# The layernorm behind the decay retrieval, made inside the retrieval

## The chip, the cores and the metric

One core of one Trainium2 chip runs the whole program, a model of eight blocks in fp32, in one launch. The metric is the device time of one execution in microseconds (us); less is better. Times of several runs are given as their median.

## The reference

Activations `h` are 32 batches of 141 tokens with 128 channels. The change lies at one seam, between the attention and the feed-forward block of layer 2:

```python
def _layernorm(x, axis=-1, eps=1e-05):
    m = jnp.mean(x, axis=axis, keepdims=True)
    v = jnp.var(x, axis=axis, keepdims=True)
    return (x - m) / jnp.sqrt(v + eps)

# _L2_attn_ref: 4 heads of 32
q, k = _l2norm(x @ shared_q_w), _l2norm(x @ shared_k_w)
v = x @ v_w                                   # v_w = basis @ v_coeffs.T
scores = q k^T * decay ** (distance - 1) * (later tokens only)
return (scores @ v) @ o_w.T * out_scale

h = h + _L2_attn_ref(_layernorm(h), ...)
h = h + _L2_ffn_ref(_layernorm(h), ...)       # this second layernorm is the one concerned
```

`_L2_ffn_ref` starts with a convolution over tokens and three projections.

## The kernel before, in words

`core.h` holds `h` in SBUF with channels on the 128 partitions and the 32 x 141 tokens along the free axis. `core.normed` holds the layernorm's output, each batch padded to 142 columns. The unit of most work is a pair of batches, 282 columns; there are 16 pairs. The program is a sequence of blocks. In each block every engine has a hand-written list of instructions in a fixed order, engines wait for each other by semaphores, and all engines meet in a barrier at the end of a block. Here the sequence is: `unit_heads` (projections, unit lengths), `decay_retrieval`, `layernorm("f2_ln")`, `project_heads` and then the sparse attention.

**decay_retrieval (L1728 to L1831).** TensorE's order is: `score(b+1)`, `fill()`, `retrieve(b)`, and after every even b `product(b//2-1)`.
- `score` (L1767): 16 matmul passes of 32 rows, the keys' products with the queries of one batch into `s_ps`, in two halves of two heads. Each half waits until VectorE has weighed that half of the batch before.
- `fill` (L1792): two products of the identity with itself into `idle_ps`, four passes of 128 columns. Nobody reads them.
- `retrieve` (L1780): the weighed scores times the values into `o_ps`, one of two banks by pair.
- `product` (L1788): the output weights times the retrieved pair, into `y_ps`; an fp32 matmul is two passes in the trace (x2).

ScalarE moves each pair from `o_ps` to `got` (L1810). VectorE multiplies each half of the scores by the decay (`weigh`, L1820) and, after every odd b from 3 on, adds `y_ps` to `core.h` (`add`, L1825). GpSimd and SyncE have no work in this block.

**layernorm (L291 to L441).** Four units of four pairs. For each pair TensorE centres `h` with one product (L330, matrix `core.centre`, identity less 1/128). The squares are made by ScalarE (L391) for even pairs, by GpSimd (L379) for odd ones; the centred values move to SBUF by ScalarE (L392) and VectorE (L411). The variances of the four pairs of a unit go to four groups of 32 rows of one bank (L339). ScalarE takes the root (L396), VectorE the reciprocal (L415), once a unit. TensorE spreads the reciprocal of pair k, from row group k, over all partitions (L349: `first_row`, 32 rows, four pairs in four row groups at once), and VectorE multiplies (L425) into `core.normed`. In the last two units and at the end stand identity products (L355), four or eight at a time. ScalarE loads the root's table at the start (L398); GpSimd clears the padding columns (L373).

**project_heads** starts with a scaling of the convolution's middle tap on VectorE (L539), the taps on ScalarE and VectorE (L511, L532, L535), and then products of full height (L497, L498, L503).

Of the kernel before, what the change touches and what calls it, by code (L numbers as in the profile page):

```python
# [1727 lines left out]
def decay_retrieval(nc, core):  # L1728
# [6 lines left out]
    with ExitStack() as ctx:  # L1735
# [15 lines left out]
        y_ps = ps("y", [P, 512])  # L1751
        idle_ps = ps("idle", [P, 512])
        s_made, weight_made, got_made, got_sb, y_made, h_made = (
            sem(n) for n in ("s_made", "weight_made", "got_made", "got_sb", "y_made", "h_made"))

        with nc.Block() as block:
            @block.tensor
            def _(pe):
# [24 lines left out]

                def product(j):
                    pe.wait_ge(got_sb, j + 1)
                    if j:
                        pe.wait_ge(h_made, j)
                    pe.matmul(y_ps[:, 0:N], o_w[:], got[j % 2][:], start=True, stop=True).then_inc(y_made, 1)  # L1788

                def fill():  # L1790
                    for n in range(2):
                        pe.matmul(idle_ps[:, n * P:(n + 1) * P], core.w["ident"][:], core.w["ident"][:], start=True, stop=True)  # L1792
# [9 lines left out]
                product(PAIRS - 1)  # L1802

            @block.scalar
            def _(act):
                for j in range(PAIRS):
# [3 lines left out]
                    act.activation(got[j % 2][:], o_ps[j % 2][:, 0:N], ACT.Copy).then_inc(got_sb, 1)  # L1810

            @block.vector
            def _(ve):
# [8 lines left out]
                def add(j):  # L1822
                    ve.wait_ge(y_made, j + 1)
                    h_j = core.h[:, j * N:(j + 1) * N]
                    ve.tensor_tensor(h_j, h_j, y_ps[:, 0:N], ALU.add).then_inc(h_made, 1)  # L1825
# [380 lines left out]
def build(nc, dram, shapes, out, stop=8):  # L2206

    with ExitStack() as ctx:
# [57 lines left out]
        decay_retrieval(nc, core)  # L2266
        layernorm(nc, core, "f2_ln", padded_out, gaps=padded[:, :, SEQ:])
# [91 lines left out]
```

## Time and profile before

| | |
|---|---|
| median of 3 runs | 2077.3 us (2076.55 to 2077.47) |
| the profiled execution | 2077.88 us, of which its span 2076.1 us |
| mean granted TensorE clock over the span | 0.927 |
| TensorE matmul (PE) | 1648.1 us busy, 79% of the span |
| VectorE (DVE) | 1561.1 us, 75% |
| ScalarE (ACT) | 1358.1 us, 65% |
| GpSimd (POOL) | 624.2 us, 30% |

PE is the matmul part of TensorE, PEld its weight loads, which run beside matmuls; SP is SyncE. A form such as `32x282 f32` gives partitions by elements of the moving operand, and `32*128` in front of it the rows and columns of the array that are used. In a timeline, rows of one kind that follow each other are merged: the first number is the start of the first, the second the time from there to the end of the last, and the bracket is the idle time of the engine before it with what ended it. A matmul's busy time contains its way through the array, so the distance of starts tells the pace, not the busy time. PEclk is the granted clock as a share of full speed (1.00 is 2.4 GHz, 0.50 is 1.2 GHz).

### The profile page before, as it was taken

What the parts mean: (1) busy time and instruction counts of PE and PEld (TensorE: products, weight loads), DVE (VectorE), ACT (ScalarE), POOL (GpSimd) and SP (SyncE); (2) the same over time, 40 slices, a digit from 0 to 9 for tenths busy, and PEclk for the clock granted to TensorE, in tenths of its full rate; (3) what the DMA queues carried; (4) which work ended last, traced back from release to release, by engine and by line L of the source; (5) the groups of instructions that cost most, each with busy time, mean ns of one, the idle gap of its engine ahead of it and who ended that gap; (6) DMA issues with size and microseconds to landing.
All of it is one profiled execution on the core that took longest, in us unless ns stands there. A gap on an engine that the chain in (4) does not pass through costs nothing. (4 is left out here: it accounts for less than half of the span.)

```text
span 2076.1 us, 42572 instructions
## 1 busy us (share of the span) xinstructions
PE 1648.1 (79%) x15116; PEld 1160.8 (56%) x15116; DVE 1561.1 (75%) x4036; ACT 1358.1 (65%) x3313; POOL 624.2 (30%) x948
## 2 busy tenths in 40 slices
PE   4799998997666666666668798877777799999996
PEld 1488884444632222333325465666666578888874
DVE  4656666876779889898884756899999555655556
ACT  2258874444049999999995212499999466666643
POOL 2135554553320000000001301276666333333322
PEclk8899999998788988888889999999999899999998
DMA  5000002010000000000000000000000000000001
GB/s 160 5 9 16 14 10 102 31 31 1 1 6 1 1 1 1 1 1 1 1 1 1 1 2 1 6 10 10 10 11 9 1 1 1 1 2 1 1 1 46
DMA packets 29011, 26.68 MB, mean 13 GB/s; under 512 B 11170, under 2 KB 23120, under 8 KB 28672
## 3 DMA queue, kind: packets, MB, share of 16 engines
q1 hardware_dynamic: 27360, 22.26, 3.6%
q8 instruction: 122, 2.00, 0.4%
q0 software_dynamic: 864, 1.43, 0.3%
q14 instruction: 89, 0.73, 0.1%
q10 hardware_dynamic: 576, 0.26, 0.0%
HBM read 16.96 MB, written 2.34 MB: 9 GB/s over the span
## 5 line engine op out<-in xcount | busy, mean ns | idle before, releaser
L1508 ACT ACTIVATE f_value<-f_at 128x9024 f32<-128x9024 int16 x62 | 472.2, 7711 | 1.8 <-DVE f_at L1538 1.8
L1488 PE MATMUL f_sum_ps<-f_value,f_cols 128*32 128x282 f32 x4096 | 312.6, 467 | 179.5 <-ACT f_value L1508 170.2
L1488 PEld LDWEIGHTS f_sum_ps<-f_value,f_cols 128*32 128x32 f32 x4096 | 146.5, 126 | 345.0 <-ACT f_value L1508 184.9
L373 POOL MEMSET normed<- 128x32 f32 (+2 forms) x5 | 0.7, 148 | 603.6 <-POOLq L69 507.5
L1526 DVE TENSOR_SCALAR f_angle<-normed,w_a_wq,w_a_wk 128x2256 int16<-128x2256 f32 x128 | 180.1, 1449 | 0.7 <-PEq L319 0.7
L820 PE MATMUL f_s_ps<-f_k_all,f_qbd 128*128 128x141 f32 x576 | 97.1, 307 | 76.2 <-ACT f_prob L904 72.5
L2026 ACT ACTIVATE a_prob<-a_s_ps,a_negmax 128x141 f32<-128x141 f32 x288 | 105.5, 376 | 76.0 <-DVE a_negmax L2061 75.2
L1904 POOL TENSOR_TENSOR a_prob<-a_prob,a_rinv 128x384 f32<-128x384 f32 x96 | 79.6, 830 | 243.3 <-DVE a_rinv L2073 243.3
L820 PEld LDWEIGHTS f_s_ps<-f_k_all,f_qbd 128*128 128x128 f32 x576 | 77.9, 197 | 98.6 <-ACT f_prob L904 62.8
L1534 DVE TENSOR_SCALAR f_at<-f_angle 128x4512 int16<-128x4512 int16 x64 | 85.5, 1335 | 39.2 <-ACT f_value L1508 38.1
L2081 DVE COPY a_pt_rest<-a_rest_ps 13x128 f32<-13x128 f32 x288 | 81.2, 282 | 39.7 <-PE a_rest_ps L1962 35.7
L624 POOL TENSOR_TENSOR a_prob<-a_prob,a_rinv 128x423 f32<-128x423 f32 x96 | 85.4, 890 | 82.5 <-DVE a_rinv L709 82.4
L805 POOL TENSOR_TENSOR f_prob<-f_prob,f_left 128x423 f32<-128x423 f32 x96 | 98.9, 1030 | 36.0 <-DVE f_left L931 27.9
L694 ACT ACTIVATE a_prob<-a_s_ps,a_negmax 128x141 f32<-128x141 f32 x288 | 104.3, 376 | 0.0
L808 POOL TENSOR_TENSOR f_prob<-f_prob,f_rinv 128x423 f32<-128x423 f32 x96 | 85.4, 890 | 53.0 <-DVE f_rinv L938 52.9
L1944 PEld LDWEIGHTS a_s_ps<-normed,a_y 128*128 128x128 f32 x576 | 80.6, 192 | 35.6 <-issue 19.1
L871 ACT ACTIVATE f_pt<-f_pt_ps 71x384 f32<-71x384 f32 x192 | 93.3, 486 | 7.5 <-PE f_pt_ps L830 7.5
L644 PE MATMUL a_s_ps<-a_k_all,a_qbd 128*128 128x141 f32 x576 | 92.5, 298 | 5.6 <-POOL a_vs L617 4.0
L2073 DVE RECIPROCAL a_rinv<-a_rsum 128x3 f32<-128x3 f32 x96 | 16.9, 176 | 101.2 <-ACT a_prob L2026 101.2
L904 ACT ACTIVATE f_prob<-f_s_ps,f_negmax 128x141 f32<-128x141 f32 x288 | 88.2, 378 | 4.7 <-ACT f_negmax L898 0.4
L1944 PE MATMUL a_s_ps<-normed,a_y 128*128 128x141 f32 x576 | 89.0, 291 | 2.2 <-ACT a_prob L2026 2.2
L644 PEld LDWEIGHTS a_s_ps<-a_k_all,a_qbd 128*128 128x128 f32 x576 | 76.7, 194 | 19.1 <-issue 14.1
(399 smaller groups left out, 4422.9 us busy)
## 6 DMA issues: line engine op xcount, KB each, us to landing
m_w<-in_m_w SPq DMA_DIRECT2D x16, 256.0 KB, 2.9
m_share<-expert_share SPq DMA_DIRECT2D x8, 512.0 KB, 9.1
f_qbd<-f_q_all SPq DMA_DIRECT2D x256, 8.8 KB, 1.8
a_qbd<-a_q_all SPq DMA_DIRECT2D x128, 17.6 KB, 1.9
out_h<-h SPq DMA_DIRECT2D x4, 564.0 KB, 2.8
tok_x<-in_x SPq DMA_DIRECT2D x4, 512.0 KB, 13.0
h<-in_txt POOLq DMA_DIRECT2D x1, 1232.0 KB, 12.3
w_f_we<-in_f_we SPq DMA_DIRECT2D x1, 1024.0 KB
```

Source lines behind the costliest of these rows:

```text
L644: mm = pe.matmul(scores(d)[:, t], qbd[b // 2 % 2][:, b % 2, r0:r0 + P], k_all[:, b * SEQ:(b + 1) * SEQ], start=True, stop=True)
L694: a = act.activation(prob[d % 5][:, t, 0:SEQ], scores(d)[:, t], ACT.Exp, bias=negmax[d % 3][:, t:t + 1], accum_out=rsum[d % 3][:, t:t + 1])
L805: pool.tensor_tensor(pr, pr, left[m % 3][:], ALU.mult).then_inc(mask_made, 1)
L820: mm = pe.matmul(scores(d)[:, t], qbd[b % 2][:, r0:r0 + P], k_all[:, b * SEQ:(b + 1) * SEQ], start=True, stop=True)
L871: act.activation(pt[b % 2][:, f, g * GROUP:(g + 1) * GROUP], pt_ps[n % 3][0:HALF, 0:GROUP], ACT.Copy, scale=1.0 / FLAG).then_inc(pt_sb, 1)
L904: a = act.activation(prob[d % 4][:, t, 0:SEQ], scores(d)[:, t], ACT.Exp, bias=negmax[d % 3][:, t:t + 1])
L1488: mm = pe.matmul(sum_ps[j % 2][q][32 * p:32 * (p + 1), 0:N], cols[:, j, r, cs], value[k % 2][:, 2 * (1 - cs) + i, t0:t0 + N], start=(r == ...
L1508: act.activation(value[k % 2][:], at[k % 2][:], ACT.Sin, bias=-math.pi, scale=STEP).then_inc(value_made, 2)
L1526: ve.tensor_scalar(angle[:, i], core.normed[:, c * T:(c + 1) * T], scale[:, n:n + 1], shift[:, n:n + 1], ALU.mult, ALU.add).then_inc(angle ...
L1534: ve.tensor_scalar(at[s][:, 0:2], angle[:], LUT - 1, None, ALU.bitwise_and).then_inc(sin_at_made, 1)
L1944: mm = pe.matmul(scores(d)[:, t], y[b % 2][:, r0:r0 + P], x_of(b), start=True, stop=True)
L2026: a = act.activation(prob[d % 4][:, t], scores(d)[:, t], ACT.Exp, bias=negmax[d % 3][:, t:t + 1], accum_out=rsum[d % 3][:, t:t + 1])
```

## The change

The call of `layernorm("f2_ln", ...)` is gone, and `decay_retrieval` is given where to write. From batch 4 on, `fill()` is replaced by the centring product of a pair (even b) or its variance product (odd b); for b < 4 it stays. ScalarE squares and moves each centred pair. The variance of pair j lands in rows 8j to 8j+7 of one bank, all pairs accumulating into it with a sliding window of a matrix that is 1/128 in 8 columns (`mean_rows`). After the last pair come one root and one reciprocal over all 128 rows; TensorE then spreads pair j from the group of 32 rows in which it lies (`pick`, one-hot at row 8(j mod 4) of the group) into one of four banks, and VectorE multiplies. `product` writes back into `o_ps` in place of `y_ps`, so `retrieve` waits for the addition (`h_made`) where it waited for the move (`got_sb`).

```diff
@@ decay_retrieval
-        y_ps = ps("y", [P, 512])
-        idle_ps = ps("idle", [P, 512])
+        cent_ps = ps("cent", [P, 512])
+        var_ps = ps("var", [P, 512])
+        ROWS, SPREAD = P // PAIRS, 4
...
+        mean_rows = sb("mean_rows", [P, 2 * P - ROWS])
+        pick = sb("pick", [P, SPREAD, P])
...
                 def retrieve(b):
                     j, c = b // 2, b % 2
                     pe.wait_ge(weight_made, 2 * (b + 1))
                     if j >= 2:
-                        pe.wait_ge(got_sb, j - 1)
+                        pe.wait_ge(h_made, j - 1)
...
                 def product(j):
                     pe.wait_ge(got_sb, j + 1)
+                    pe.matmul(o_ps[j % 2][:, 0:N], o_w[:], got[j % 2][:], start=True, stop=True).then_inc(y_made, 1)
+
+                def centre(j):
+                    pe.wait_ge(h_made, j + 1)
                     if j:
-                        pe.wait_ge(h_made, j)
-                    pe.matmul(y_ps[:, 0:N], o_w[:], got[j % 2][:], start=True, stop=True).then_inc(y_made, 1)
+                        pe.wait_ge(cent_sb, j)
+                    pe.matmul(cent_ps[:, 0:N], core.centre[:], core.h[:, j * N:(j + 1) * N], start=True, stop=True).then_inc(cent_made, 1)
+
+                def variance(j):
+                    if j == 0:
+                        pe.wait_ge(rows_set, 1)
+                    pe.wait_ge(sq_made, j + 1)
+                    at = P - ROWS * (j + 1)
+                    pe.matmul(var_ps[:, 0:N], mean_rows[:, at:at + P], sq[j % 2][:], start=(j == 0), stop=(j == PAIRS - 1)).then_inc(var_made, 1)
+
+                def spread(j):
+                    if j >= SPREAD:
+                        pe.wait_ge(normed_made, j - SPREAD + 1)
+                    rows = slice(32 * (j // SPREAD), 32 * (j // SPREAD + 1))
+                    pe.matmul(s_ps[:, j % SPREAD, 0:N], pick[rows, j % SPREAD], std[rows, :], start=True, stop=True).then_inc(spread_made, 1)
...
-                    fill()
+                    if b < 4:
+                        fill()
+                    elif b % 2 == 0:
+                        centre(b // 2 - 2)
+                    else:
+                        variance(b // 2 - 2)
                     retrieve(b)
                     if b and b % 2 == 0:
                         product(b // 2 - 1)
                 product(PAIRS - 1)
+                for j in range(PAIRS - 2, PAIRS):
+                    centre(j)
+                    variance(j)
+                pe.wait_ge(pick_made, 1)
+                pe.wait_ge(inv_made, 1)
+                for j in range(PAIRS):
+                    spread(j)
+
+            @block.gpsimd
+            def _(pool):
+                pool.memset(mean_rows[:], 0.0).then_inc(cleared, 1)
+                pool.wait_ge(cleared, 1)
+                pool.memset(mean_rows[:, P - ROWS:P], 1.0 / P).then_inc(rows_set, 1)
+                pool.memset(gaps, 0.0)
 
             @block.scalar
             def _(act):
+                def leave_centred(j):
+                    act.wait_ge(cent_made, j + 1)
+                    if j >= 2:
+                        act.wait_ge(var_made, j - 1)
+                    act.activation(sq[j % 2][:], cent_ps[:, 0:N], ACT.Square).then_inc(sq_made, 1)
+                    act.activation(cent[:, j], cent_ps[:, 0:N], ACT.Copy).then_inc(cent_sb, 1)
+
+                act.activation(first[:], core.eps[:], ACT.Sqrt)
                 for j in range(PAIRS):
                     act.wait_ge(got_made, 2 * (j + 1))
                     if j >= 2:
                         act.wait_ge(y_made, j - 1)
                     act.activation(got[j % 2][:], o_ps[j % 2][:, 0:N], ACT.Copy).then_inc(got_sb, 1)
+                    if j:
+                        leave_centred(j - 1)
+                leave_centred(PAIRS - 1)
+                act.wait_ge(var_made, PAIRS)
+                act.activation(std[:], var_ps[:, 0:N], ACT.Sqrt, bias=core.eps[:, 0:1]).then_inc(std_made, 1)
...
+                def normalise(j):
+                    ve.wait_ge(spread_made, j + 1)
+                    ve.wait_ge(cent_sb, j + 1)
...
+                    for out, cols in pieces(j):
+                        op = ve.tensor_tensor(out, x[:, :, cols], r[:, :, cols], ALU.mult)
+                    op.then_inc(normed_made, 1)
 
                 for b in range(BATCH):
                     weigh(b)
+                    if b == 1:
+                        ve.tensor_reduce(row[:], core.w["ident"][:].rearrange("p (g i e) -> p e i g", g=4, i=SPREAD)[:, 0], AX.X, ALU.add).then_inc(row_made, 1)
+                        ve.wait_ge(row_made, 1)
+                        ve.tensor_copy(pick[:], row[:].unsqueeze(2).broadcast_to([P, SPREAD, P])).then_inc(pick_made, 1)
                     if b >= 3 and b % 2:
                         add(b // 2 - 1)
                 add(PAIRS - 1)
+                ve.wait_ge(std_made, 1)
+                ve.reciprocal(std[:], std[:]).then_inc(inv_made, 1)
+                for j in range(PAIRS):
+                    normalise(j)
@@ build
-        decay_retrieval(nc, core)
-        layernorm(nc, core, "f2_ln", padded_out, gaps=padded[:, :, SEQ:])
+        decay_retrieval(nc, core, padded_out, padded[:, :, SEQ:])
```

## Rows read from the trace of the kernel before

**Rows 1.** Busy us by stretch: PE, PEld, DVE, ACT, POOL, PEclk, DMA share, GB/s.

```profile
1202.00:1271.50 69.50, 67.59 (x1184) 48.30 (x1184) 42.42 (x80) 6.51 (x16) 0.00 (x0) 1.00 0.01 2
1271.50:1296.70 25.20, 21.66 (x128) 13.30 (x128) 16.65 (x28) 8.43 (x22) 5.37 (x9) 0.86 0.00 1
1296.70:1331.00 34.30, 29.45 (x192) 25.46 (x192) 29.67 (x49) 14.22 (x25) 3.01 (x6) 1.00 0.02 5
```

**Rows 2.** The timeline, one pair of the retrieval: start, us, engine, line, operation, tiles.

```profile
1230.04 0.74 PE L1788 MATMUL a_y_ps<-a_got,a_o_w 128*128 128x282 f32 x2
...
1230.71 0.62 PE L1767 MATMUL a_s_ps<-a_qk_all 32*71 32x71 f32 x16
...
1231.26 0.71 PE L1792 MATMUL a_idle_ps<-w_ident 128*128 128x128 f32 x4
...
1231.90 0.57 PE L1780 MATMUL a_o_ps<-a_weight,a_v_all 71*32 71x141 f32 x16
...
1232.40 0.77 PE L1767 MATMUL a_s_ps<-a_qk_all 32*71 32x71 f32 x16
...
1234.24 0.74 PE L1788 MATMUL a_y_ps<-a_got,a_o_w 128*128 128x282 f32 x2
```

**Rows 3.** The timeline, the end of the retrieval.

```profile
1270.04 0.74 PE L1788 MATMUL a_y_ps<-a_got,a_o_w 128*128 128x282 f32 x2 [0.53 <-ACT a_got L1810]
1270.82 0.45 DVE L1825 TENSOR_TENSOR h<-h,a_y_ps 128x282 f32<-128x282 f32 x1 [1.76 <-PE a_y_ps L1788]
```

**Rows 4.** The timeline, the layernorm's end and the projection's first matmul.

```profile
1284.96 0.76 PE L349 MATMUL f_ln_rstd_ps<-f_ln_std,first_row 32*128 32x282 f32 x8 [0.56 <-DVE f_ln_std L415]
...
1285.78 1.52 DVE L425 TENSOR_TENSOR normed<-f_ln_cent,f_ln_rstd_ps 128x282 f32<-128x282 f32 x4 [0.23 <-PE f_ln_rstd_ps L349]
...
1293.21 1.30 PE L349 MATMUL f_ln_rstd_ps<-f_ln_std,first_row 32*128 32x282 f32 x8
...
1294.59 1.52 DVE L425 TENSOR_TENSOR normed<-f_ln_cent,f_ln_rstd_ps 128x282 f32<-128x282 f32 x4 [1.72 <-PE f_ln_rstd_ps L349]
...
1296.79 0.15 DVE L539 TENSOR_SCALAR f2p_middle<-w_f_pos_w 128x1 f32<-128x1 f32 x1 [0.68 <-PEq L319]
...
1299.65 0.71 PE L497 MATMUL f2p_q_ps<-f2p_xc,w_f_wq 128*128 128x282 f32 x2 [3.17 <-DVE f2p_xc L535]
```

**Rows 5.** Groups by line, 1271.5 to 1296.7: count, busy us, mean ns, idle before.

```profile
L415 DVE RECIPROCAL f_ln_std<-f_ln_std 128x282 f32<-128x282 f32 x4 | 7.5, 1898 | 0.2 <-ACT f_ln_std L396 0.2
...
L391 ACT ACTIVATE f_ln_sq<-f_ln_cent_ps 128x282 f32<-128x282 f32 x8 | 3.2, 406 | 5.5 <-PE f_ln_cent_ps L330 5.5
...
L396 ACT ACTIVATE f_ln_std<-f_ln_var_ps,eps 128x282 f32<-128x282 f32 x4 | 2.0, 501 | 2.4 <-PE f_ln_var_ps L339 2.4
```

**Rows 6.** The timeline of TensorE alone: products on groups of 32 rows.

```profile
1101.85 1.13 PE L1473 MATMUL f_y_ps<-f_sums,f_proj 32*128 32x282 f32 x16
1102.80 0.65 PE L1473 MATMUL f_sum_ps<-w_wp_w,f_proj 32*128 32x282 f32 x8
```

**Rows 7.** Busy time and granted clock (PEclk) by stretch, around two falls.

```profile
1198.00:1202.00 4.00, 3.70 (x18) 3.44 (x18) 1.82 (x4) 0.00 (x0) 0.00 (x0) 0.50 0.00 0
1202.00:1204.00 2.00, 1.33 (x28) 0.90 (x30) 1.12 (x3) 0.00 (x0) 0.00 (x0) 0.95 0.04 8
1284.00:1288.00 4.00, 1.89 (x19) 0.55 (x17) 3.77 (x8) 1.54 (x4) 1.27 (x2) 0.94 0.00 0
1288.00:1294.00 6.00, 6.00 (x32) 4.54 (x32) 4.43 (x6) 0.00 (x0) 0.00 (x0) 0.50 0.01 3
1294.00:1296.00 2.00, 2.00 (x22) 1.56 (x15) 1.42 (x4) 0.00 (x0) 0.00 (x0) 0.91 0.00 0
1298.00:1300.00 2.00, 0.35 (x2) 0.33 (x3) 1.96 (x3) 1.53 (x3) 0.86 (x1) 1.00 0.00 0
```

**Rows 8.** The timeline of VectorE alone, behind the second weighing.

```profile
1206.23 1.10 DVE L1820 TENSOR_TENSOR a_weight<-a_s_ps,a_decay 71x424 f32<-71x424 f32 x2 [1.14 <-PE a_s_ps L1767]
```

**Rows 9.** Groups by line, 1296.7 to 1331: a copy of 512 elements.

```profile
L548 DVE COPY f_v_all<-f2p_v_ps 71x512 f32<-71x512 f32 x16 | 10.9, 683 | 1.4 <-PE f2p_v_ps L503 1.4
```

More of the change, by code:

```diff
@@ L1750, in decay_retrieval @@
         o_ps = [ps(f"o{s}", [P, 512]) for s in range(2)]
-        y_ps = ps("y", [P, 512])
-        idle_ps = ps("idle", [P, 512])
+        cent_ps = ps("cent", [P, 512])
+        var_ps = ps("var", [P, 512])
+        ROWS, SPREAD = P // PAIRS, 4
+        cent = sb("cent", [P, PAIRS, N])
+        sq = [sb(f"sq{s}", [P, N]) for s in range(2)]
+        std = sb("std", [P, N])
+        first = sb("first", [P, 1])
+        mean_rows = sb("mean_rows", [P, 2 * P - ROWS])
+        row = sb("row", [P, SPREAD])
+        pick = sb("pick", [P, SPREAD, P])
         s_made, weight_made, got_made, got_sb, y_made, h_made = (
             sem(n) for n in ("s_made", "weight_made", "got_made", "got_sb", "y_made", "h_made"))
+        cleared, rows_set, row_made, pick_made = (sem(n) for n in ("cleared", "rows_set", "row_made", "pick_made"))
+        cent_made, sq_made, cent_sb, var_made, std_made, inv_made, spread_made, normed_made = (
+            sem(n) for n in ("cent_made", "sq_made", "cent_sb", "var_made", "std_made", "inv_made", "spread_made", "normed_made"))
         with nc.Block() as block:
@@ L1785, in product @@
                     pe.wait_ge(got_sb, j + 1)
+                    pe.matmul(o_ps[j % 2][:, 0:N], o_w[:], got[j % 2][:], start=True, stop=True).then_inc(y_made, 1)
+                def centre(j):
+                    pe.wait_ge(h_made, j + 1)
                     if j:
[L1787 to L1788 removed]
+                        pe.wait_ge(cent_sb, j)
[11 more added lines that the diff above has]
+                    pe.matmul(s_ps[:, j % SPREAD, 0:N], pick[rows, j % SPREAD], std[rows, :], start=True, stop=True).then_inc(spread_made, 1)
                 def fill():
                     for n in range(2):
[L1792 removed]
+                        pe.matmul(cent_ps[:, n * P:(n + 1) * P], core.w["ident"][:], core.w["ident"][:], start=True, stop=True)
                 score(0)
@@ L1824, in add @@
                     h_j = core.h[:, j * N:(j + 1) * N]
-                    ve.tensor_tensor(h_j, h_j, y_ps[:, 0:N], ALU.add).then_inc(h_made, 1)
+                    ve.tensor_tensor(h_j, h_j, o_ps[j % 2][:, 0:N], ALU.add).then_inc(h_made, 1)
+                def normalise(j):
+                    ve.wait_ge(spread_made, j + 1)
+                    ve.wait_ge(cent_sb, j + 1)
+                    x = cent[:, j].rearrange("p (b n) -> p b n", n=SEQ)
+                    r = s_ps[:, j % SPREAD, 0:N].rearrange("p (b n) -> p b n", n=SEQ)
+                    for out, cols in pieces(j):
+                        op = ve.tensor_tensor(out, x[:, :, cols], r[:, :, cols], ALU.mult)
+                    op.then_inc(normed_made, 1)
                 for b in range(BATCH):
                     weigh(b)
+                    if b == 1:
+                        ve.tensor_reduce(row[:], core.w["ident"][:].rearrange("p (g i e) -> p e i g", g=4, i=SPREAD)[:, 0], AX.X, ALU.add).then_inc(row_made, 1)
+                        ve.wait_ge(row_made, 1)
+                        ve.tensor_copy(pick[:], row[:].unsqueeze(2).broadcast_to([P, SPREAD, P])).then_inc(pick_made, 1)
                     if b >= 3 and b % 2:
```

2 lines of the change are left out of this document (1 added, 1 removed).

## The prediction

> **What bounds the kernel now.** I read the page's engine shares first (in the table above): no engine is full over the span, so the answer lies in the stages. The busy time by stretch comes next [rows 1]. The retrieval (1202.0 to 1271.5) holds TensorE at 67.6 of 69.5 us, at the full clock (2.4 GHz). The layernorm behind it (1271.5 to 1296.7) has no full engine: TensorE 21.7 of 25.2 us, part of that idle products and part at a granted mean of 0.86, VectorE 16.7, ScalarE 8.4. The projection behind it is full of TensorE and VectorE work again, at clock 1.00. Then the timeline. One pair of batches in the retrieval lasts 4.20 us, from product to product (1230.04 to 1234.24) [rows 2]: product 0.67, score 0.55, identity products 0.64, retrieve 0.50, score 0.70, identity products 0.64, retrieve 0.50. The second score is longer because its second half waits for VectorE's weighing. So the identity products hold 1.28 us of TensorE in each pair and nobody reads them: useful work of the same length can stand there for nothing.
>
> **What goes.** From the start of the last product (1270.04) [rows 3] to the end of the last multiply of the layernorm (1294.59 + 1.52 = 1296.11) [rows 4] are 26.07 us. In them 16 centring products, 16 squares, four roots and four reciprocals of 1.90 us (7.5 us together) [rows 5] are made, four pairs at a time.
>
> **What comes into the retrieval.** From b = 4 on each identity slot holds a centring product (even b) or a variance product (odd b). Each is two passes of 282 columns with 128 x 128 weights, the shape of L1788, whose slot is 0.67 us [rows 2]; the slot of L1792 is 0.64. That is 0.03 us more in each of 28 slots. In the odd slot it is hidden, as the score behind it waits 0.15 us for VectorE anyway. 14 even slots are left: 0.4 us. The bounds are 0 and 28 x 0.03 = 0.8. The waits: centring of pair j stands behind a score that waited for a weighing that VectorE issues after the addition it needs, so it adds none. The variance comes one slot later; in between lie retrieve, product and score (0.50 + 0.67 + 0.55 = 1.7 us), while the square takes 0.41 [rows 5]. Queued behind the square on ScalarE is the move of the next pair (L1810), not due for over 2 us. ScalarE gets 0.8 us more in 4.2, having had 0.41 (6.51 us over 16 moves) [rows 1], so the cover is wide. If it were gone, TensorE would stand in its bound stage. Taking o_ps for the product in place of y_ps costs nothing: the new wait of retrieve for h_made is met by the weighing it waits for already.
>
> VectorE makes `pick` once behind weigh(1): a reduction of 16 elements to 4 and a copy of 512 elements, whose nearest row is L548 with 0.68 us [rows 9]. Twice that row, 1.4 us, bounds both together. VectorE has a hole of 1.14 us there [rows 8], which hides them but for 0.3 at the most; I take 0.1, between 0 and 0.3. GpSimd's three memsets lie in a stage where it has nothing, ScalarE's table load ahead of its first move. SyncE's queue is untouched, and no DMA moves.
>
> **The new end.** From the last product on everything is a chain, worked out from the same start, 1270.04:
> - product(15) 0.74 [rows 3], centre(14) right behind it, two passes of 0.24: 1271.26;
> - square of pair 14, 0.41 and 0.04 for the signal: 1271.71;
> - variance(14), 0.05 for the signal and 0.74 as L1788: 0.79, then centre(15) behind it 0.48: 1272.98;
> - square 0.45, variance(15) 0.79: 1274.22;
> - one root over all, 0.50 [rows 5] and 0.04: 1274.76;
> - one reciprocal, 0.05 and 1.92: 1276.73. Its shape is that of one of the old four, so 5.7 us of VectorE go;
> - spread(0) till VectorE starts: 0.06, and 0.82 as from L349 (1284.96) to L425 (1285.78) [rows 4]: 1277.6;
> - 15 more spreads. Here the new code is worse than the old: formerly four spreads went to four groups of 32 rows at once, and a unit of four took as long as one. Now four spreads in a row use the same 32 rows and stand behind one another. The rows of L1473 [rows 6] have 16 passes in four row groups: 1101.85 to 1102.80 is 0.95 us for four passes of each group, 0.24 a pass. So a spread is 0.475, longer than the multiply it feeds (0.38 each when four run on), and TensorE sets the pace: 15 x 0.475 = 7.1, less one pass of 0.24 at each of three changes of group: 6.4;
> - the last multiply 0.45: 1284.45.
>
> That is 14.4 us in place of 26.07, 11.7 less. The way from there into the next stage (1296.11 to 1296.79) stays. With 0.4 and 0.1 lost before, **11.2 us** are gained at a full clock.
>
> **The clock.** It takes part of this back. Granted clock [rows 7]: from 1284 to 1288 matmuls were busy 1.89 of 4 us, and it fell, to 0.50 (1.2 GHz) from 1288 on. It came back in 1294 to 1296, TensorE having been full for 6 us; earlier it came back by 1202 to 1204, after 3.70 of 4 us of work from 1198 on. In the new chain TensorE does almost nothing from variance(15)'s end until spread(0), 2.6 us, and nothing in the wait before it, and no identity products stand there. I take it that the spreads start at 1.2 GHz for 4 us: at half speed a cost of 2.0 us. The bounds are 0 and all of the spreads, 15 x 0.475 = 7.1. That half speed nearly doubles such spreads is seen at L349: 0.76 us at 1284.96, 1.30 at 1293.21 [rows 4].
>
> The second place is behind the stage. The old one ends with identity products; the new ends with the last spread, and the projection's first matmul comes 2.86 us after the stage's start (1296.79 to 1299.65) [rows 4]. With the last multiply and the barrier between, that is 4.2 us of standing. The projection, full of TensorE at 1.00 now [rows 1], then begins at 1.2 GHz for some 4 us: 2.0 us more, bounds 0 and 3.4 (half of 6.8 us, which is how long the low stretch lasted by the means of its three rows, 0.94, 0.50 and 0.91).
>
> **Sum:** 11.2 - 2.0 - 2.0 = 7.2 us. The profiled execution took 2077.88 us (span 2076.1 and 1.8 around it), 0.6 above the median of 2077.3. Against its own time this gives 2070.7, against the median 2070.1.
>
> **Rivals.**
> - The clock stays up in both places, because the stretches of standing are short: 11.2 us, 2066.1. For it: at 1298 to 1300, with matmuls busy 0.35 of 2 us, it was still 1.00 [rows 7]. Against it: in both holes TensorE stands longer in one piece than it did ahead of 1288. Chance 0.08.
> - Spreads in one row group don't lift the clock, or both low stretches are at their bounds: 11.2 - 7.1 - 3.4 = 0.7 us, 2076.6; a middle case, about 2073.5. For it: only 32 of 128 rows work. Against it: nothing in the rows ties the clock to rows used. Chance 0.06.
> - The load is exposed between passes in one row group. What a load costs when nothing hides it is at most the slot of L1788 less its two passes, 0.67 - 0.48 = 0.19 us [rows 2]; on 30 passes 5.7, so 1.5 us are gained, 2075.8. Against it speak [rows 6], where four passes of each group run on at 0.24. For it: there four groups take turns, so the load has neighbours to hide behind. Chance 0.04. The rule of the Trainium skill cited above (TensorE: Matmul & The Clock Gate) would do this.
> - Slower than before: the centring or variance product waits in its slot, for the addition or for the square behind ScalarE's queue, and TensorE stands in its full stage. From 0.26 us a slot, 28 x 0.26 = 7.2, it eats the gain; at 0.5 it is 14 us, less 7.2: 2084.1. For it: the loop has no slack on TensorE. Against it: the distances above (1.7 us against 0.45). Chance 0.03.
>
> **The numbers.** The forecast, with the clock lost in both places, has 0.79. What a measurement of this kernel can tell from no change is about 0.2%, 4.2 us. Faster by more holds for the forecast, for the kept clock and for a part of the others, 0.88; within it 0.09; slower 0.03. The range reaches from 2066.6 (the clock kept almost throughout) to 2073.4 (both low stretches of double length, 3.4 us each at most, and some of the loop's bound).
>
> **What would show it.** In the retrieval the pair stays at 4.2 to 4.3 us with L1792 gone from b = 4 on; no wait of TensorE for ScalarE or for h in it. One reciprocal of 1.9 us. Spreads 0.475 us apart at full clock, 0.95 at half, multiplies at the same pace. Granted clock 0.50 at the start of the spreads and of the projection. From the last product's start to the last multiply's end 14.4 us and about 2 for the clock. Wrong would be: a pair above 4.4 us, multiplies 0.38 apart, or TensorE at 1.00 through the projection's first 4 us.

## The result, and the profile after

| | before | after |
|---|---|---|
| median | 2077.09 us of 8 runs (2075.62 to 2078.9) | 2070.15 us of 8 runs (2068.92 to 2071.1) |
| profiled execution, its span | 2077.88, 2076.1 | 2070.84, 2069.1 |
| mean granted clock over the span | 0.927 | 0.926 |

The ratio is 0.9966, with a 95% interval of 0.9956 to 0.9976: 6.9 us faster. The forecast was 2070.1. That the two agree so closely is partly chance, as the table of stretches below shows. It was read from the timelines of the two profiled executions; the forecast is the prediction's.

| stretch, us | before | after | difference | forecast |
|---|---|---|---|---|
| start of the span to the first score of the retrieval | 1201.99 | 1201.47 | -0.52 | 0 |
| first score to last product | 68.05 | 68.50 | +0.45 | +0.5 |
| last product to the end of the last multiply | 26.07 | 18.45 | -7.62 | -11.7 + 2.0 |
| to the stage's start (L539) | 0.68 | 0.32 | -0.36 | 0 |
| to the projection's first product (L497) | 2.87 | 2.86 | 0 | 0 |
| to its last product (L503) | 29.18 | 31.94 | +2.76 | +2.0 |
| to the first score of the sparse attention | 3.90 | 3.88 | 0 | 0 |
| to the end of the span | 743.4 | 741.6 | -1.7 | 0 |
| sum | | | -7.0 | -7.2 |

The change's own stretches give -4.8 us. The other -2.2 lie where both kernels do the same work. First comes busy time by stretch (PE, PEld, DVE, ACT, POOL, PEclk, DMA share, GB/s), in the kernel after; the lines answer to [rows 1].

```profile
1202.00:1271.50 69.50, 67.99 (x1121) 41.61 (x1114) 42.95 (x82) 17.54 (x47) 0.00 (x0) 1.00 0.01 2
1271.50:1288.70 17.20, 13.12 (x38) 8.96 (x38) 8.53 (x17) 1.63 (x5) 0.00 (x1) 0.65 0.00 1
1288.70:1327.00 38.30, 32.21 (x192) 27.43 (x192) 29.76 (x49) 14.22 (x25) 4.29 (x9) 0.89 0.02 4
```

ScalarE's work in the retrieval has gone from 6.5 to 17.5 us and the clock is still 1.00. The new end has a mean clock of 0.65, and the projection, 1.00 before, is at 0.89. The same view in shorter stretches says where the clock was low:

```profile
1272.00:1276.00 4.00, 1.64 (x6) 0.67 (x4) 1.29 (x1) 1.20 (x3) 0.00 (x0) 1.00 0.00 0
1276.00:1278.00 2.00, 1.23 (x3) 0.99 (x4) 0.62 (x1) 0.00 (x0) 0.00 (x0) 0.69 0.03 8
1278.00:1288.00 10.00, 9.93 (x31) 7.01 (x29) 6.20 (x16) 0.00 (x0) 0.00 (x0) 0.50 0.00 0
1288.00:1291.00 3.00, 0.00 (x0) 0.00 (x0) 1.72 (x4) 2.03 (x4) 2.11 (x3) 0.50 0.00 0
1291.00:1297.00 6.00, 5.39 (x16) 4.38 (x17) 3.17 (x5) 1.02 (x2) 0.00 (x0) 0.50 0.02 4
1297.00:1299.00 2.00, 2.00 (x13) 1.60 (x12) 1.22 (x3) 1.24 (x2) 0.00 (x0) 0.94 0.07 16
```

It is one low stretch, not two with a recovery between: from 1276.7, the start of the spreads, through all of them and on to 1297.2, some 20.5 us. In the stretch ahead of it matmuls were busy 1.64 of 4 us. The spreads kept TensorE full for 9.93 of 10 us and the clock did not come back.

The timeline of one pair in the retrieval, which answers to [rows 2]:

```profile
1229.27 0.41 ACT L1859 ACTIVATE a_sq<-a_cent_ps 128x282 f32<-128x282 f32 x1 [0.90 <-PE a_cent_ps L1805]
...
1229.66 0.74 PE L1799 MATMUL a_o_ps<-a_got,a_o_w 128*128 128x282 f32 x2
...
1230.33 0.62 PE L1780 MATMUL a_s_ps<-a_qk_all 32*71 32x71 f32 x16
...
1230.88 0.74 PE L1812 MATMUL a_var_ps<-a_sq,a_mean_rows 128*128 128x282 f32 x2
...
1232.71 0.74 PE L1805 MATMUL a_cent_ps<-h,centre 128*128 128x282 f32 x2
...
1233.89 0.74 PE L1799 MATMUL a_o_ps<-a_got,a_o_w 128*128 128x282 f32 x2
```

A pair lasts 4.23 us (1229.66 to 1233.89), where it lasted 4.20. The variance product at 1230.88 uses the square that ended at 1229.68, so it had been ready for 1.2 us. In the view of waits from 1205 to 1268 the two products wait for no tile, only for their own issue (us in total, times, longest):

```profile
PEld a_cent_ps L1805 <- issue: 2.6, 14, 0.2
PEld a_var_ps L1812 <- issue: 2.4, 13, 0.2
```

The timeline of the end, which answers to [rows 3, 4]:

```profile
1269.97 0.74 PE L1799 MATMUL a_o_ps<-a_got,a_o_w 128*128 128x282 f32 x2 [0.53 <-ACT a_got L1867]
...
1273.40 0.74 PE L1812 MATMUL a_var_ps<-a_sq,a_mean_rows 128*128 128x282 f32 x2 [0.50 <-ACT a_sq L1859]
1274.18 0.50 ACT L1872 ACTIVATE a_std<-a_var_ps,eps 128x282 f32<-128x282 f32 x1 [0.54 <-PE a_var_ps L1812]
1274.71 1.92 DVE L1908 RECIPROCAL a_std<-a_std 128x282 f32<-128x282 f32 x1 [3.51 <-ACT a_std L1872]
...
1276.77 11.16 PE L1818 MATMUL a_s_ps<-a_std,a_pick 32*128 32x282 f32 x32 [2.63 <-DVE a_std L1908]
1278.08 0.45 DVE L1895 TENSOR_TENSOR normed<-a_cent,a_s_ps 128x282 f32<-128x282 f32 x1 [1.46 <-PE a_s_ps L1818]
1279.02 0.45 DVE L1895 TENSOR_TENSOR normed<-a_cent,a_s_ps 128x282 f32<-128x282 f32 x1 [0.49 <-PE a_s_ps L1818]
...
1280.90 1.56 DVE L1895 TENSOR_TENSOR normed<-a_cent,a_s_ps 128x282 f32<-128x282 f32 x4 [0.49 <-PE a_s_ps L1818]
...
1282.95 0.81 DVE L1895 TENSOR_TENSOR normed<-a_cent,a_s_ps 128x282 f32<-128x282 f32 x2 [0.49 <-PE a_s_ps L1818]
...
1285.92 1.56 DVE L1895 TENSOR_TENSOR normed<-a_cent,a_s_ps 128x282 f32<-128x282 f32 x4 [0.49 <-PE a_s_ps L1818]
1287.97 0.45 DVE L1895 TENSOR_TENSOR normed<-a_cent,a_s_ps 128x282 f32<-128x282 f32 x1 [0.49 <-PE a_s_ps L1818]
...
1288.74 0.15 DVE L539 TENSOR_SCALAR f2p_middle<-w_f_pos_w 128x1 f32<-128x1 f32 x1 [0.32 <-PEq L1769]
...
1291.61 1.28 PE L497 MATMUL f2p_q_ps<-f2p_xc,w_f_wq 128*128 128x282 f32 x2 [3.67 <-DVE f2p_xc L535]
```

Up to the reciprocal's end (1276.63) the chain is 6.66 us, 6.69 by the forecast. Behind it stand 1.45 to the first multiply (forecast 0.87), 9.89 for the other 15 (forecast 6.4 and 2.0) and 0.45. Multiplies are 0.94 us apart, which is a spread at 1.2 GHz, except where the spreads go to the next 32 rows: there four run on (1280.90), two (1282.95) and four again (1285.92). So TensorE sets the pace, and at half speed.

### The profile page after: what moved, and what is told of

It is laid out like the page before. It is cut to its first block and busy times, and to the rows that moved or that the text cites. A ratio compares the mean times of both kernels' runs of the same rounds, so it can differ in the third digit from the quotient of the medians.

```text
span 2069.1 us, 42284 instructions
## 1 busy us (share of the span) xinstructions
PE 1639.4 (79%) x14972; PEld 1150.3 (56%) x14972; DVE 1553.8 (75%) x4027; ACT 1363.1 (66%) x3326; POOL 619.4 (30%) x942
```

## The experiments

**The theory** after this result: the gain at full clock is about 11 us, and the clock takes back the rest; it falls in the hole under the root and the reciprocal, and passes on 32 rows do not bring it back. **Rivals**: the order of the spreads (one row group at a time) costs the time, whatever the clock; a length of time must pass, whatever TensorE does; the retrieval would be faster or slower with other work in the slots. The table gives the stretches as above, and the low stretches of the granted clock that touch the time from the retrieval's end to the projection's; the difference is the median's from that of the kernel before, run beside it (2077.09 us for the change, 2076.32, 2076.7 or 2076.65 for the others). A ratio is not made from the two medians, but their quotient lies within its interval each time.

| kernel | loop | end | to stage | to first product | projection | low clock, us | difference |
|---|---|---|---|---|---|---|---|
| before | 68.05 | 26.07 | 0.68 | 2.87 | 29.18 | 1287.5-1294.4 | |
| after | 68.50 | 18.45 | 0.32 | 2.86 | 31.94 | 1276.7-1297.2 | -6.9 |
| e1_turns | 68.53 | 15.18 | 0.32 | 2.87 | 31.88 | 1276.2-1293.3 | -10.0 |
| e2_ahead | 68.50 | 16.19 | 0.32 | 2.86 | 31.36 | 1280.0-1293.7 | -3.1 |
| e3_behind | 68.53 | 18.45 | 2.24 | 3.81 | 29.11 | 1276.7-1293.8 | -6.3 |
| e5_order | 68.54 | 12.88 | 2.24 | 3.22 | 29.10 | 1278.4-1285.2 | -9.8 |
| e6_fill_too | 74.79 | 17.91 | 0.32 | 2.86 | 30.81 | 1281.6-1298.7 | +0.3 |
| e7_full_height | 68.53 | 15.12 | 0.32 | 2.87 | 31.90 | 1286.3-1293.1 | -11.1 |
| e8_full_only | 68.51 | 16.80 | 0.32 | 2.86 | 30.85 | 1276.9-1280.3, 1290.5-1293.9 | -7.4 |
| e9_full_all | 68.49 | 14.22 | 0.32 | 2.87 | 29.18 | none | -15.8 |
| e10_changed_again | 68.53 | 18.45 | 0.32 | 2.87 | 31.94 | 1274.6-1295.1 | -6.8 |
| b1_no_loop_fill | 84.59 | 27.55 | 0.69 | 2.86 | 29.18 | 1185.5-1291.3, 1305.0-1311.8 | +18.1 |
| b2_no_ln_idle | 68.23 | 25.15 | 0.32 | 2.86 | 30.63 | 1288.2-1301.8 | +0.5 |

**e1_turns: the spreads take turns over the four row groups.**

```diff
-                def spread(j):
+                def spread(i):
...
-                    rows = slice(32 * (j // SPREAD), 32 * (j // SPREAD + 1))
-                    pe.matmul(s_ps[:, j % SPREAD, 0:N], pick[rows, j % SPREAD], std[rows, :], start=True, stop=True).then_inc(spread_made, 1)
+                    rows = slice(32 * (i % SPREAD), 32 * (i % SPREAD + 1))
+                    pe.matmul(s_ps[:, i % SPREAD, 0:N], pick[rows, i // SPREAD], std[rows, :], start=True, stop=True).then_inc(spread_made, 1)
...
-                def normalise(j):
+                def normalise(i):
+                    j = SPREAD * (i % SPREAD) + i // SPREAD
...
```

> The spreads take turns over the four groups of 32 rows (pair order 0, 4, 8, 12, 1, ...), everything else as in the changed kernel, where the 15 steps from the first multiply to the last took 9.9 us at 1.2 GHz. Theory (spreads of one row group stand behind one another and set the pace): now VectorE sets it, 0.38 us a multiply, 5.7 us for the 15 steps even at 1.2 GHz, so 4.2 us less than the changed kernel, about 2066.0. Rival (the multiplies are late for another reason, such as the clock alone or the signal from TensorE to VectorE for each pair): the steps stay near 0.66 us and the time within 1 us of 2070.2.

2066.32 us (2064.93 to 2068.0), ratio 0.9954 (0.9941 to 0.9967). VectorE's timeline:

```profile
1277.53 1.52 DVE L1896 TENSOR_TENSOR normed<-a_cent,a_s_ps 128x282 f32<-128x282 f32 x4 [1.46 <-PE a_s_ps L1818]
1279.38 1.53 DVE L1896 TENSOR_TENSOR normed<-a_cent,a_s_ps 128x282 f32<-128x282 f32 x4 [0.32 <-PE a_s_ps L1818]
1281.22 1.52 DVE L1896 TENSOR_TENSOR normed<-a_cent,a_s_ps 128x282 f32<-128x282 f32 x4 [0.32 <-PE a_s_ps L1818]
1283.07 1.53 DVE L1896 TENSOR_TENSOR normed<-a_cent,a_s_ps 128x282 f32<-128x282 f32 x4 [0.32 <-PE a_s_ps L1818]
```

Four spreads at once are a unit of 1.85 us, and VectorE works 1.52 of it. The end is 3.27 us shorter at the same low clock. So the order had a price of its own, 3.3 us at 1.2 GHz. The expectation had 4.2, with VectorE setting the pace: 5.7 us for the 15 steps. They took 6.62, as VectorE still waits 0.32 us for TensorE ahead of each four. The clock stayed low here too, with four passes of 32 rows side by side.

**e2_ahead: TensorE gets something to do under the root and the reciprocal.**

```diff
+                for _ in range(10):
+                    pe.matmul(o_ps[0][:, N:N + P], core.w["ident"][:], core.w["ident"][:], start=True, stop=True)
                 pe.wait_ge(pick_made, 1)
                 pe.wait_ge(inv_made, 1)
```

> Ten identity products (20 passes) stand between the last variance product and the first spread, where TensorE waited 2.6 us for the root and the reciprocal. Theory (the clock fell because TensorE stood there): the granted clock is 1.00 through the spreads, passes of one row group are 0.24 us apart, and the 15 steps take 5.7 to 6.6 us instead of 9.9: 3.5 to 4.2 us less, about 2066.3. Rival A (a weight load is not hidden in the same row group at full clock): passes 0.34 apart or more, 15 steps 8 us. Rival B (the fall has another cause): clock 0.50 at the spreads as before, and the identity products at half speed delay the first spread by up to 2 us: 2070 to 2072.

2073.25 us (2068.22 to 2079.11), ratio 0.9982 (0.9973 to 0.9991). Busy time by stretch, then VectorE's timeline:

```profile
1276.00:1280.00 4.00, 3.60 (x20) 2.70 (x19) 3.03 (x8) 0.00 (x0) 0.00 (x0) 1.00 0.00 0
1280.00:1286.00 6.00, 5.56 (x17) 3.64 (x14) 4.01 (x10) 0.00 (x0) 0.00 (x0) 0.50 0.00 0
```

```profile
1277.40 3.78 DVE L1897 TENSOR_TENSOR normed<-a_cent,a_s_ps 128x282 f32<-128x282 f32 x9 [0.89 <-PE a_s_ps L1818]
1281.67 0.45 DVE L1897 TENSOR_TENSOR normed<-a_cent,a_s_ps 128x282 f32<-128x282 f32 x1 [0.49 <-PE a_s_ps L1818]
1282.61 0.45 DVE L1897 TENSOR_TENSOR normed<-a_cent,a_s_ps 128x282 f32<-128x282 f32 x1 [0.49 <-PE a_s_ps L1818]
```

The spreads start at 2.4 GHz, and at 1280.0 the clock falls in the midst of them, with matmuls busy 3.60 of the 4 us before. So the hole made the fall earlier but it is not needed for it, and the expectation of 1.00 through all spreads missed. The first nine multiplies tell the price at full clock: eight steps in 3.33 us. Three of them, up to the fourth multiply at 1278.82, are 0.475 each. The other five take 1.90 together, 0.38 each, which is VectorE's own pace: the next row group's spreads had run ahead. The forecast's arithmetic, 8 x 0.475 less 0.24 at each of two changes, gives the same 3.32 by another way. The end is 2.3 us shorter, but the total is worse than that of the change. From the first sparse score to the end of the span this kernel takes 747.0 us against 741.6, with the clock low from 1331.2 to 1348.3 for one thing. The edit reaches no work there; why the clock is low for longer there stays open.

**e3_behind: something to do at both sides of the stage's border.**

```diff
                 for j in range(PAIRS):
                     spread(j)
+                for _ in range(5):
+                    pe.matmul(o_ps[0][:, N:N + P], core.w["ident"][:], core.w["ident"][:], start=True, stop=True)
@@ project_heads
+                    for _ in range(10):
+                        pe.matmul(q_ps[0][:, N:N + P], W["ident"][:], W["ident"][:], start=True, stop=True)
```

> Five identity products behind the last spread, and ten at the head of the projection, where TensorE waited 2.9 us for the convolution. Theory: the projection runs at 1.00 from its first product on; it took 2.75 us longer than before from first to last product in the changed kernel, so 2.7 us less, 2067.5, if the clock is up again when the fills start. Rival: the clock is still at 0.50 from the spreads, ten products take 4.4 us instead of 2.2 and delay the first real product by 1.5 us; then it recovers earlier in the projection, and the sum is within 1.5 us of 2070.2.

2070.05 us (2067.53 to 2079.75), ratio 0.9977 (0.9964 to 0.999). TensorE's timeline:

```profile
1287.84 2.50 PE L1848 MATMUL a_o_ps<-w_ident 128*128 128x128 f32 x10
1290.64 3.97 PE L488 MATMUL f2p_q_ps<-w_ident 128*128 128x128 f32 x20 [0.30 <-PEq L1771]
1294.45 0.64 PE L499 MATMUL f2p_q_ps<-f2p_xc,w_f_wq 128*128 128x282 f32 x2
```

The projection now runs at full clock and is 2.83 us shorter, so this is what the low clock cost it. But the five products stand at half speed between the last spread and the barrier (+1.92), and the ten delay the first product (+0.95). Nothing is left of the 2.8 us, and the expected 2067.5 did not come: the clock was still at 0.50 when these products started.

**e5_order: e1, e2 and e3 together, and centre(14) ahead of product(15).**

```diff
+                centre(PAIRS - 2)
                 product(PAIRS - 1)
-                for j in range(PAIRS - 2, PAIRS):
-                    centre(j)
-                    variance(j)
+                variance(PAIRS - 2)
+                centre(PAIRS - 1)
+                variance(PAIRS - 1)
```

> All three (turns, products ahead, products behind), and the centring product of pair 14 moved ahead of the last output product. Theory: 15 steps of 0.38 us = 5.7 us at clock 1.00, projection at 1.00, the chain in front of the root shorter by 0.8 us: 4.2 + 2.7 + 0.8 + 0.5 (first spread at full clock) = 8.2 us less than the changed kernel, 2062.0. Rival (the gains overlap, since the clock is lost only once for both places): 5 us less, 2065.

2066.55 us (2064.73 to 2068.59), ratio 0.9958 (0.9945 to 0.997). The end is 12.88 us, the shortest of all, and the projection is at full clock, but the products behind the spreads, at a clock that had fallen at 1278.4, still cost 1.92 and 0.36. The expectation was 2062.0. The median is no better than e1's, though the five stretches of the table are 2.8 us shorter together: from the first sparse score on, the profiled execution takes 743.4 us, and that of e1 741.5.

**e6_fill_too: two identity products more ahead of 14 centring products in the retrieval.** It tests whether the slots of the retrieval have room.

```diff
                 def centre(j):
...
+                    if j < PAIRS - 2:
+                        fill()
```

> The changed kernel with two identity products (four passes of 0.11) put back in front of each of the 14 centring products in the loop. Theory (TensorE is the bound of the loop, and the change pays because it uses slots that were there): 14 x 0.44 = 6.2 us more, loop 74.7 us instead of 68.5, 2076.4. Rival (VectorE's weighing is late as often): less than 3 us more.

2076.97 us (2075.0 to 2085.34), ratio 1.0006 (0.999 to 1.0022). The loop is 6.29 us longer, 0.45 for each of the 14: there is no room, TensorE bounds it. Had the products of the layernorm not taken the place of others, the retrieval would have become longer by them.

**b1_no_loop_fill: the kernel before without `fill()` in the retrieval.** It asks what the replaced products did.

```diff
                     if b + 1 < BATCH:
                         score(b + 1)
-                    fill()
                     retrieve(b)
```

> The kernel before, without the identity products of the retrieval loop. Theory (the slots were free only in so far as something had to fill them): TensorE's own work in a pair is 4.20 - 1.28 = 2.9 us, VectorE has 2.65 us plus its waits, so a pair takes about 3.3 us and the loop 54 instead of 68; if the clock holds, 2063, and the change's gain at the end could be had beside it only by paying for the slots. Rival (the products kept the clock up): it falls to 0.50 in the loop, a pair takes 4.5 to 5.5 us, and the kernel is slower, 2085 or more.

2094.82 us (2093.04 to 2098.08), ratio 1.0074 (1.0048 to 1.0099): slower, though 1.28 us of work a pair are gone. Busy time by stretch, and TensorE's timeline:

```profile
1202.00:1285.00 83.00, 82.35 (x1042) 51.27 (x1038) 41.98 (x79) 6.11 (x15) 0.00 (x0) 0.50 0.01 2
```

```profile
1240.99 1.31 PE L1788 MATMUL a_y_ps<-a_got,a_o_w 128*128 128x282 f32 x2
1242.23 1.01 PE L1767 MATMUL a_s_ps<-a_qk_all 32*71 32x71 f32 x16
...
1246.27 1.31 PE L1788 MATMUL a_y_ps<-a_got,a_o_w 128*128 128x282 f32 x2
```

TensorE is busy 82.35 of 83 us and is granted 0.50 all the way; a pair lasts 5.28 us. The clock does not fall here: both kernels enter the retrieval at 0.50, and the low stretch, over at 1202.2 in the kernel before, lasts until 1291.3. With the identity products, or with the change's products in their place, it is granted 1.00. So nobody read them, but the clock needed them. "For nothing", as the prediction had it, was true only because the new products keep the clock as well.

**b2_no_ln_idle: the kernel before without identity products in this layernorm.**

```diff
                 def idle(n):
+                    if tag == "f2_ln":
+                        return
```

> The kernel before, without the identity products of the layernorm concerned. Theory: they stood ahead of the last two units' spreads at half clock, so the layernorm ends 2.2 us earlier, and the projection starts at 0.50 and takes 2.7 us longer, as in the changed kernel: 2077.6, and none of the change's gain comes from taking them out. Rival (the projection's start keeps its clock, so part of the gain was theirs): 2074.9.

2077.15 us (2074.63 to 2089.22), ratio 1.0 (0.9983 to 1.0017). The layernorm is 0.92 us shorter (expected 2.2) and the border 0.36, down to 0.32 as after the change; the projection is 1.45 longer (expected 2.7), the clock being low up to 1301.8. It shows two things: the border's 0.36 us were those products, and leaving them out is paid for in the next stage.

**e7_full_height: e2, and each spread reads all 128 rows.** The weights are one column of the identity, broadcast, so the row of the pair is picked from all rows.

```diff
-                    rows = slice(32 * (j // SPREAD), 32 * (j // SPREAD + 1))
-                    pe.matmul(s_ps[:, j % SPREAD, 0:N], pick[rows, j % SPREAD], std[rows, :], start=True, stop=True).then_inc(spread_made, 1)
+                    one = core.w["ident"][:, ROWS * j:ROWS * j + 1].broadcast_to([P, P])
+                    pe.matmul(s_ps[:, j % SPREAD, 0:N], one, std[:], start=True, stop=True).then_inc(spread_made, 1)
```

> Identity products ahead of the spreads as in the run before, and each spread as a product over all 128 rows (weights: one column of the identity, repeated) instead of 32: same number of passes and columns, no two at once. In the run with 32 rows the clock fell 3.4 us after the first spread though passes ran on without a gap. Theory (32 rows at a time don't keep the clock): now it stays at 1.00 through all spreads, 15 steps take 15 x 0.475 = 7.1 us, and from the last product to the last multiply 15.2 us instead of 18.45; about 2067. Rival (the fall there had to do with the time since the loop, not with rows): it falls again in the middle, 15 steps take more than 10 us, above 2070.

2065.65 us (2064.5 to 2066.47), ratio 0.9931 (0.9907 to 0.9954). Busy time by stretch, and VectorE's timeline:

```profile
1276.00:1284.00 8.00, 7.84 (x32) 6.00 (x32) 6.83 (x16) 0.00 (x0) 0.00 (x0) 1.00 0.00 0
1284.00:1286.00 2.00, 0.00 (x0) 0.00 (x0) 0.75 (x3) 1.13 (x2) 1.36 (x3) 1.00 0.00 0
1286.00:1287.50 1.50, 0.00 (x0) 0.00 (x0) 1.46 (x3) 1.43 (x3) 0.74 (x1) 0.58 0.00 0
```

```profile
1276.79 7.57 DVE L1897 TENSOR_TENSOR normed<-a_cent,a_s_ps 128x282 f32<-128x282 f32 x16 [0.90 <-PE a_s_ps L1818]
```

The same sixteen products, on 128 rows in place of 32, behind the same ten identity products: no fall at 1280, the clock is 1.00 to the end of the spreads. Fifteen steps take 7.12 us, 0.475 each. The fall now comes only while TensorE stands at the border, and the projection pays 2.7 us.

**e8_full_only: the full height alone, the hole left as in the change.**

```diff
-                    rows = slice(32 * (j // SPREAD), 32 * (j // SPREAD + 1))
-                    pe.matmul(s_ps[:, j % SPREAD, 0:N], pick[rows, j % SPREAD], std[rows, :], start=True, stop=True).then_inc(spread_made, 1)
+                    one = core.w["ident"][:, ROWS * j:ROWS * j + 1].broadcast_to([P, P])
+                    pe.matmul(s_ps[:, j % SPREAD, 0:N], one, std[:], start=True, stop=True).then_inc(spread_made, 1)
```

> The changed kernel with full-height spreads and nothing else, so without products ahead of them. The forecast had the clock low for some 4 us of the spreads and then up; with 32 rows it stayed at 0.50 for all of them. Theory (rows at work decide, not the gap alone): the clock is at 0.50 when the spreads start, as in the changed kernel, and comes back within 4 to 7 us, so the spreads take 7.1 + 2 to 3.5 us, last product to last multiply 17 to 18.6 us; full height costs the overlap between groups, so the total is 2068.5 to 2070. Rival (once fallen it stays for the whole stage, whatever the rows): 15 x 0.95 = 14.2 us, 22.2 us for the stretch, 2074.

2069.29 us (2068.32 to 2070.73), ratio 0.9964 (0.9951 to 0.9977). Busy time by stretch:

```profile
1276.00:1278.00 2.00, 1.11 (x3) 0.87 (x4) 0.74 (x1) 0.00 (x0) 0.00 (x0) 0.72 0.00 0
1278.00:1280.00 2.00, 2.00 (x6) 1.47 (x5) 0.90 (x2) 0.00 (x0) 0.00 (x0) 0.50 0.00 0
1280.00:1287.00 7.00, 6.41 (x27) 4.74 (x25) 6.28 (x14) 0.00 (x0) 0.00 (x0) 0.98 0.00 0
```

The clock falls in the hole, as after the change, and is back 3.4 us later, within the spreads. The change's own spreads did not bring it back in 11.2 us. So the length of time is not the cause; the form of the passes is. The new form differs in more than the rows (128 in place of 32): its spreads never run two at once, and its weights are a repeated column. No run takes these apart.

**e9_full_all: e7, centre(14) ahead of product(15), two identity products behind the spreads and eleven at the head of the projection.**

```diff
                 for j in range(PAIRS):
                     spread(j)
+                for _ in range(2):
+                    pe.matmul(o_ps[0][:, N:N + P], core.w["ident"][:], core.w["ident"][:], start=True, stop=True)
@@ project_heads
+                    for _ in range(11):
+                        pe.matmul(q_ps[0][:, N:N + P], W["ident"][:], W["ident"][:], start=True, stop=True)
```

> Full-height spreads, ten identity products ahead of them, two behind, eleven at the head of the projection, and the centring product of pair 14 moved ahead of the last output product. Theory: last product to last multiply 15.1 - 0.8 = 14.3 us from the same point (the product itself starts 0.4 later), clock 1.00 from there into the projection, whose stretch from first to last product is 29.2 instead of 31.9 us: 2065.65 - 0.8 - 2.7 = 2062.1. Rival (the gap ahead of the projection still drops the clock, or the products there delay the first real one): 2064 to 2065.

2060.84 us (2060.49 to 2063.11), ratio 0.9927 (0.9914 to 0.994): faster than both kernels. Busy time by stretch, and TensorE's timeline:

```profile
1274.00:1283.00 9.00, 8.47 (x38) 6.60 (x36) 7.62 (x17) 0.00 (x0) 0.00 (x0) 1.00 0.00 0
1283.00:1286.00 3.00, 2.69 (x22) 2.53 (x22) 1.81 (x4) 2.54 (x4) 2.11 (x3) 1.00 0.00 0
1286.00:1292.00 6.00, 5.90 (x38) 5.17 (x39) 5.03 (x8) 2.24 (x5) 0.00 (x0) 1.00 0.03 8
```

```profile
1282.26 0.61 PE L1851 MATMUL a_o_ps<-w_ident 128*128 128x128 f32 x4
1283.23 2.69 PE L488 MATMUL f2p_q_ps<-w_ident 128*128 128x128 f32 x22 [0.36 <-PEq L1771]
1286.10 0.71 PE L499 MATMUL f2p_q_ps<-f2p_xc,w_f_wq 128*128 128x282 f32 x2 [0.18 <-DVE f2p_xc L537]
```

At full clock the products behind the spreads are done before the last multiply is, and those at the head end before the first product can start, so neither costs anything: the border is 0.32 and 2.87 us. Against the kernel before, the change's stretches give 11.8 us (0.4 lost in the loop, 11.85 and 0.36 gained). The rest of the 15.8 lies elsewhere.

**e10_changed_again: the changed kernel, unaltered,** beside e8 and e9.

> The changed kernel unaltered, beside the other two on the same chip, to have its time and the phase of its clock once more. Theory: 2070.2 within 1 us; 0.50 through all spreads and into the projection again (a low stretch of about 20 us).

2069.84 us (2064.78 to 2080.64), ratio 0.9975 (0.9961 to 0.9989). Every stretch of the table is the same within 0.03 us, the low stretch is 20.5 us again, and the total still moves by several us between executions. So a stretch is a finer measure than the total.

## Why the prediction was right, and where it was not

- **The retrieval: right.** A pair is 4.23 us, the loop +0.45, and no product waits. The slower rival, a wait in the slot, did not come.
- **The chain up to the reciprocal: right,** 6.66 us against 6.69, and one reciprocal of 1.92.
- **The border: 0.36 us better** than "the way into the next stage stays". b2 shows that the old end's identity products were what held it.
- **The projection: right in kind, too small.** It began at 1.2 GHz, and for 5.6 us, as the low stretch was the same one. It cost 2.76 us (2.83 by e3), not 2.0, within the bound of 3.4.
- **Elsewhere:** -0.52 us ahead of the retrieval is chance, the same code starts there between 1199.3 and 1202.3 in the kernels run. The -1.7 behind the first sparse score goes with the clock again. The first 14 us there, granted 0.76 against 0.66 for the same work before, give 0.4. Most of it, 1.9 us, lies further on, at the next layernorm: from L938's row at 1621.65 to the last multiply (L425, 1654.14) the kernel before takes 32.49 us at a granted 0.78, and the same rows after the change (1616.06 to 1646.68) 30.62 at 0.86. Behind it some 0.5 us are lost again. Both executions of the changed kernel have 741.6 us behind the first sparse score, and before and b2 743.4. But other kernels with the change have from 739.6 (e9) to 747.0 (e2) there, and e5 and e6 743.4 as before. So it is no gain that comes with the change as such; why the low stretches fall where they do was not tested.

So 1.5 and 0.6 us too little were charged to the spreads and 0.8 to the projection, and 0.4, 0.5 and 1.7 us came from where nothing was forecast. The sum fell on the forecast because these cancel. The range holds it; the sum was not earned step by step. Without the last two, which no step foresaw, the result would have stood at 2072.4.

The forecast at full clock was a gain of 11.2 us, with an end of 14.4. No run has the change's own spreads at full clock throughout; the nearest are e7 and e9, with spreads of full height. In e7 the end is 15.12, and less the 0.7 us that the forecast took off for three changes of row group this is 14.4. In e9, with one product moved as well, it is 14.22, and the stretches give 11.8 us. Of the 11.2, 4.8 us arrived in the change's stretches: the low clock took 4.1 us in the spreads and 2.8 in the projection, and the border gave 0.4. So the gain at full clock was sized rightly as far as these runs tell, and more than half of it was lost to a clock that the change's own spreads kept down.

## What to carry to other kernels

Work that nobody reads may be what holds the clock: put useful products of the same form in its place, and look at what form the next stretch has, not only whether TensorE is busy. When a stage shrinks, write down where TensorE stands in the new one, and ask of each such place whether the products behind it have ever been seen to bring the clock back. And when a total comes out as forecast, compare it stretch by stretch: here it was half cancellation.

## What the runs showed of the hardware that was not expected

- TensorE, busy 9.93 of 10 us with passes on 32 rows, stayed at 0.50, and in e2 it fell to 0.50 while it ran them. In the same place passes on 128 rows stayed at 1.00 (e7) or came back within 3.4 us (e8). The retrieval's passes on 32 and 71 rows, with only L1788's two of full height in a pair, ran for 85 us at 0.50 once the identity products were gone (b1). The runs show this for these forms. They do not say what the chip looks at, nor whether it is the rows alone.
- Products of different row groups pass one another. After the change the four multiplies from 1280.90 run on, so the fourth starts at about 1282.0. An estimate from the timeline: from a spread's start to its multiply are 1.31 us (1276.77 to 1278.08), 0.94 for two passes and 0.37 for the way. The fourth multiply's spread is the third of its row group; six passes of 0.47 and the way are 3.2 us, so that group began by about 1278.8. The spread of the multiply at 1280.90 is issued ahead of that group and began only at about 1279.6. The Trainium skill (TensorE: Matmul & The Clock Gate, "What overlaps and what doesn't") has matmuls start strictly in the program's order; this trace disagrees.
